# Low parts of one pair a round by an accumulating DMA, in a two-layer interaction kernel

## The chip, the cores and the metric

One Trainium2 chip; the kernel runs on 8 of its cores, each with an eighth of the batch and all of the weights. No core talks to another. The metric is the device time in microseconds (us) of the slowest core. Engines are named as in the profile: PE is TensorE (PEld its weight loads), DVE is VectorE, ACT is ScalarE, POOL is GpSimd, SP is SyncE.

## The reference, cut to what matters

```python
def _cin(x, weights, biases):            # x: (1024, 32, 64), two weights (128, h*32)
    hidden = x
    for i, (w, b) in enumerate(zip(weights, biases)):
        z = einsum('bhd,bfd->bhfd', hidden, x).reshape(B, hidden.shape[1] * F, D)
        y = relu(einsum('bcd,oc->bod', z, w) + b[None, :, None])
        if i != n_layers - 1:
            hidden, direct = y[:, :64, :], y[:, 64:, :]
        else:
            direct = y
        finals.append(direct)
    return concatenate(finals, axis=1).sum(-1)
```

Every layer multiplies its hidden fields with the 32 input fields elementwise and contracts all products with a weight matrix. It is float32 throughout.

## The kernel before, in words

A core has 128 samples x 64 positions, 8192 columns, cut into 16 chunks of 512 columns. For each chunk layer 1 has 4 tiles of products (128 rows x 512 columns, half of the symmetric products, and the squares apart), and layer 2 has 16. Two tiles make a pair, which is one step: 2 steps of layer 1 and 8 of layer 2 for each chunk. Steps stand in a fixed order, in rounds of ten: places 0 and 1 are layer 1 of the next chunk, places 2 to 9 are layer 2 of this one. The first two steps of layer 1 come before round 0, and round 15 has no places 0 and 1, so there are 160 steps. Every engine walks the same list in its own queue.

A step begins on DVE (`product`, L776), which multiplies a factor kept in PSUM (`row_ps`, `hidden_ps` or `swapped_ps`) with two tiles of `x_rot`. What follows depends on the step's kind, one letter in `KINDS`:

- N, native: PE multiplies the float32 product with float32 weights (L464), which it does in two instructions for each tile.
- P: ACT rounds the product to float32r (`zh`, `round_high`, L534), PE multiplies `zh` with the high and low parts of the weights (`high_part`, L474), POOL makes `zl = z - zh` (`subtract`, L309), and PE multiplies `zl` with the high weights (`low_part`, L485).
- V: as P, but the product goes to the single PSUM buffer `z_ps` and DVE subtracts, two steps later in its queue.

P and V are the split kinds. Their high part is 4 matmuls, their low part 2. The low part stands behind the high part in PE's queue by 1 step (V) or 3 (P), `lows_at` keeps them in the order of the steps. In a split step PE does its own high part first and then the low parts that stand there; in a native step the low parts come first. `z`, `zh` and `zl` are rings of six slots; semaphores hold DVE, ACT and POOL to them.

Between the roundings ACT has its other work, at fixed places of each round: the copy of `swapped` at place 3, the copy of the next row at 4 (`copy_row`), `relu_hidden` at 5, `relu_direct` at 7, half of `relu_top` (four small activations with their read-outs) and `copy_hidden` at 8, the other half at 9. Four chunks' squares are made together at place 3 of rounds 3, 7 and 11. SP issues all DMAs: the swaps of `hidden` after place 5, the moves of the squares and the loads of `x_rot` for a later round after place 6.

POOL has no DMA. The list `KINDS` is written by hand, ten letters for each of the 16 rounds. PE's order follows from it, from `LOW_LAG` and from `lows_at`. No planner is behind it.

Of the kernel before, what the change touches and what calls it, by code (L numbers as in the profile page):

```python
# [21 lines left out]
ALU = mybir.AluOpType  # L22
# [5 lines left out]
P = 128  # L28
# [22 lines left out]
SQ_ALONE = 2  # L51
SQ_ROWS = 3 * QUAD

POOL, DVE, NATIVE, SPLIT, ANY = "P", "V", "N", "PV", "PVN"


ORDER = "1122222222"
ORDER_FIRST = "1122222222"

KINDS = (  # L60
    "NNNPNPNNNP", "PVPNPVPPNP", "PVPNPVPPNP", "PVPNPVPNVP",
    "PVPNPPPVPN", "PVPPPPNNVP", "PVPPPPNNVP", "PVPNPPPNVP",
    "PVPNPVPPPN", "PVPNPVPPNP", "PVPPVPNVPN", "PVPNPVPPPN",
    "PVPNPVPPNP", "PVPNPPPNVP", "PPVPPVNPNP", "VVVPPVPPVN",
)

JOINED = "0100010000"

# [12 lines left out]
SUB_LAG = 2  # L81
LOW_LAG_DVE, LOW_LAG_POOL = 1, 3
LOW_LAG = {DVE: LOW_LAG_DVE, POOL: LOW_LAG_POOL}

WARM = 7

# [55 lines left out]
def lows_at():  # L142

    at, place = [[] for _ in STEPS], 0
    for s in STEPS:
        if s.kind in SPLIT:
            place = max(place, s.n + LOW_LAG[s.kind])
            at[min(place, len(STEPS) - 1)].append(s)
    return at


def joined(step):

    if step.n + 1 == len(STEPS) or step.round < 0 or JOINED[step.at] == "0" or follows(step):
        return False
    then = STEPS[step.n + 1]
    return ((step.layer, step.chunk, step.k + 1) == (then.layer, then.chunk, then.k) and DVE not in (step.kind, then.kind)
            and then.k != HIDDEN_HALF and step.n % RING < RING - 1)


# [8 lines left out]


LOWS_AT = lows_at()
assert STEPS[-1].kind == NATIVE


def wait(eng, sem, value):
# [5 lines left out]
def build(nc, x_rots, x_rows, x_own, x_first, w_first, w2, out_direct, out_top):  # L181
    with ExitStack() as ctx:
        def sb(name, shape, dt=F32):
            return ctx.enter_context(nc.sbuf_tensor(name, shape, dt))
# [11 lines left out]

        z = sb("z", [P, RING, PAIR * C])
        zh, zl = sb("zh", [P, RING, PAIR * C], F32R), sb("zl", [P, RING, PAIR * C], F32R)

        x_sq, sq = sb("x_sq", [P, C]), sb("sq", [P, C])  # L200
        sq_high, sq_low = sb("sq_high", [P, SQ_BUF, C], F32R), sb("sq_low", [P, SQ_BUF, C], F32R)
# [39 lines left out]
        s_low = {POOL: sem("s_low_pool"), DVE: sem("s_low_dve")}  # L241
        s_mmhigh = sem("s_mmhigh")
        s_mmlow = sem("s_mmlow")
        s_sq = sem("s_sq")
        s_sql = sem("s_sql")
        s_x_sq = sem("s_x_sq")
# [181 lines left out]
        def _(pe):  # L428
# [3 lines left out]
            def high_part(step):  # L432
                y = sums_of(step)
                if step.first() and (step.layer, step.chunk) == (2, 1):

                    pe.wait_ge(s_hidden_ps, hiddens(1))
                    pe.wait_ge(s_hidden, 2)
                    pe.wait_ge(s_direct, 4)
                if step.first() and step.layer == 1 and step.chunk > 1:

                    pe.wait_ge(s_hidden_ps, hiddens(min(step.chunk, HALVED) - 1))
                    pe.wait_ge(s_hidden, step.chunk)
                    pe.wait_ge(s_direct, 2 * step.chunk)
                if step.first() and step.layer == 2 and step.chunk >= Y2BUF:

                    pe.wait_ge(s_sum_top, BPC * (step.chunk - Y2BUF + 1))

                if step.layer == 2 and step.chunk == 0:
                    if step.kind == NATIVE:
                        pe.wait_ge(s_w2[w2_quarter(step)], 16)  # L450
                    else:
                        pe.wait_ge(s_w2high, w2_quarter(step) + 1)
                        pe.wait_ge(s_w2low, w2_quarter(step) + 1)
                if step.layer == 1 and step.chunk == 0:
                    pe.wait_ge(s_folded, step.k + 1)
                if step.layer == 1 and step.kind != NATIVE:
                    pe.wait_ge(s_w1high, 1)
                    pe.wait_ge(s_w1low, 1)
                if step.kind == NATIVE:
                    w = folded_w1 if step.layer == 1 else raw_w2  # L460

                    pe.wait_ge(s_prod, step.n + 1)
                    for j in range(PAIR):
                        mm = pe.matmul(y, w[:, step.k * PAIR + j, :],  # L464
                                       z[:, slot(step), j * C:(j + 1) * C], start=step.first() and j == 0,
                                       stop=step.layer == 2 and step.last() and j == PAIR - 1,
                                       skip_group_check=True)
                else:
                    wh, wl = (w1h, w1l) if step.layer == 1 else (w2h, w2l)

                    pe.wait_ge(s_high, count(step.n + 1, SPLIT))
                    for j in range(PAIR):
                        for w in (wh, wl):
                            mm = pe.matmul(y, w[:, step.k * PAIR + j, :],  # L474
                                           zh[:, slot(step), j * C:(j + 1) * C],
                                           start=step.first() and j == 0 and w is wh,
                                           stop=False, skip_group_check=True)
                mm.then_inc(s_mmhigh, 1)

            def low_part(step):  # L480
                wh = w1h if step.layer == 1 else w2h

                pe.wait_ge(s_low[step.kind], count(step.n + 1, step.kind))
                for j in range(PAIR):
                    mm = pe.matmul(sums_of(step), wh[:, step.k * PAIR + j, :],  # L485
                                   zl[:, slot(step), j * C:(j + 1) * C], start=False,
                                   stop=step.layer == 2 and step.last() and j == PAIR - 1,
                                   skip_group_check=True)
                mm.then_inc(s_mmlow, 1)

            def squares(chunk):
                if chunk == 0:
# [17 lines left out]
            for step in STEPS:  # L510
                if step.kind != NATIVE:
                    high_part(step)
                for low in LOWS_AT[step.n]:
                    low_part(low)
                    if low.layer == 1 and low.last():
                        squares(low.chunk)
                if step.kind == NATIVE:
                    high_part(step)
                    if step.layer == 1 and step.last():
                        squares(step.chunk)  # L520

        @block.scalar
        def _(act):
            def round_high(step):
# [8 lines left out]
                from_z = z_ps[:, :] if step.kind == DVE else z[:, slot(step), :]  # L533
                act.activation(zh[:, slot(step), :], from_z, ACT.Copy).then_inc(s_high, 1)  # L534

            def summed(layer, chunk):

                act.wait_ge(s_mmhigh, LAST_OF[layer, chunk].n + 1)
                wait(act, s_mmlow, count(LAST_OF[layer, chunk].n + 1, SPLIT))
                if layer == 1:  # L540
                    act.wait_ge(s_sqmm, chunk + 1)

# [110 lines left out]
            for step in STEPS[T1 // PAIR:]:  # L653
                if step.kind in SPLIT:
                    round_high(step)
                if step.round == 0 and step.at in ROUND_W2_AT:
                    round_w2(1 + ROUND_W2_AT.index(step.at))
                for half in range(2):
# [18 lines left out]
        def _(pool):  # L677
# [8 lines left out]
            def low_squares(g):  # L686
# [4 lines left out]
                                   sq_high[rows, g % SQ_BUF, :].bitcast(F32), ALU.subtract)\  # L691
                    .then_inc(s_sq_low, 1)

            def low_w2(i):
                at = slice(i * QUARTER, (i + 1) * QUARTER)

                pool.wait_ge(s_w2high, i + 1)
                pool.tensor_tensor(w2l[:, at, :], raw_w2[:, at, :], w2h[:, at, :].bitcast(F32),  # L698
                                   ALU.subtract).then_inc(s_w2low, 1)
# [23 lines left out]
            for step in STEPS[T1 // PAIR:]:  # L723
                if step.kind == POOL:
                    subtract(pool, step)
                if step.round == 0 and step.at in LOW_W2_AT:
                    low_w2(1 + LOW_W2_AT.index(step.at))
                for g in range(GROUPS_SQ):
                    if step.at == SQUARE_GROUP_AT[g > 0] and step.round == squares_round(g):
                        low_squares(g)  # L730

        @block.vector
        def _(dve):
            def z_free(step):

                if step.kind == DVE:
                    wait(dve, s_low[DVE], count(step.n, DVE))
                elif step.n >= RING:
                    used = STEPS[step.n - RING]
                    if used.kind == NATIVE:  # L740
                        dve.wait_ge(s_mmhigh, used.n + 1)
                    elif used.kind == POOL:
                        dve.wait_ge(s_low[POOL], count(used.n + 1, POOL))
# [15 lines left out]
            def product(step):  # L759
# [10 lines left out]
                factor = bass.AP(at.tensor, at.offset, [at.ap[0], [0, tiles], [1, C]])  # L770
                if step.kind == DVE:
                    to = z_ps[:, :].rearrange("p (t c) -> p t c", c=C)
                else:
                    to = z[:, slot(step):slot(step) + len(together), :]
                    to = to.rearrange("p s (t c) -> p (s t) c", c=C)
# [106 lines left out]
```

## Time and profile before

| | us |
|---|---|
| runs of the kernel before | 255.33, 275.96, 276.12 (median 275.96) |
| the profiled execution | 254.79 |
| its span, slowest core | 252.99 (all cores 251.2 to 253.0) |
| granted clock of PE, by core | 0.998 to 1.000 |

The profiled execution is read throughout. Its span runs from the first instruction to the last on the slowest core; 1.8 us lie around it. A share of busy time says how much an engine did, not whether others waited for it; that is read in the waits and in the chain.

### The profile page before, as it was taken

Reading aid. Unit: us, or ns where it says so; the run is one execution under the profiler, and the core shown is the slowest. Engines: PE = TensorE matmul, PEld = TensorE weight load, DVE = VectorE, ACT = ScalarE, POOL = GpSimd, SP = SyncE. Lnnn points to the kernel's source line nnn. Section 1 sums busy time; section 2 is a strip of 40 time slices with the busy share of each in tenths; the row PEclk is TensorE's granted clock in tenths of the full one; section 3 lists DMA queues with packets and bytes.
Section 4 is the critical chain, followed back from the end, with each engine's and each line's share of the span. In section 5 each row is a group of like instructions: output and inputs, shape, how many; then the busy total and the mean of one; then the engine's idle time right before and its main releaser. Section 6 shows DMA issues by size and latency. Waiting matters only on the chain.

```text
span 253.0 us, 3446 instructions; the slowest of 8 cores (251.2 to 253.0 us)
## 1 busy us (share of the span) xinstructions
PE 247.8 (98%) x914; PEld 172.0 (68%) x914; DVE 232.4 (92%) x226; ACT 219.4 (87%) x481; POOL 227.1 (90%) x108
## 2 busy tenths in 40 slices
PE   8999999999999999999999999999999999999994
PEld 3444566777777876776777777786777777786662
DVE  2889999799999998999999999999999999996991
ACT  2678979899898999899997989979998998978872
POOL 0659999999969999999999999995999999998890
PEclk9999999999999999999999999999999999999999
DMA  5979887979768695888849697696968777612000
GB/s 154 309 181 209 266 223 224 265 209 205 223 178 246 138 248 167 201 266 157 263 103 279 191 227 216 113 291 158 267 162 241 196 203 220 164 68 65 5 0 10
DMA packets 18644, 47.52 MB, mean 188 GB/s; under 512 B 3200, under 2 KB 3328, under 8 KB 18624
## 3 DMA queue, kind: packets, MB, share of 16 engines
q1 hardware_dynamic: 18624, 47.30, 69.6%
q14 instruction: 13, 0.11, 0.2%
q8 instruction: 7, 0.11, 0.2%
HBM read 38.54 MB, written 0.10 MB: 153 GB/s over the span
## 4 chain that ended last, share of the span: by engine, by line
PE 88%; ACT 4%; issue 3%; DVE 2%; POOL 2%; ACTq 0%; DVEq 0%; POOLq 0%
PE y L474 41%; PE y L464 21%; PE y L485 21%; PE y L509 4%; ACT zh L534 2%; DVE z L776 1%; PE y L501 1%; POOL zl L309 1%; ACT top L595 1%; ACT hidden_ps L553 1%; POOL w2l L698 0%; DVE z_ps L776 0%; ACT direct L575 0%; ACT top L603 0%; DVE sum_top L798 0%
## 5 line engine op out<-in xcount | busy, mean ns | idle before, releaser
L309 POOL TENSOR_TENSOR zl<-z,zh 128x1024 fp32r<-128x1024 f32 x89 | 211.0, 2410 | 8.7 <-ACT zh L534 8.4
L534 ACT ACTIVATE zh<-z 128x1024 fp32r<-128x1024 f32 x89 | 94.3, 1071 | 9.9 <-DVE z L776 9.6
L474 PE MATMUL y<-zh,w2h 128*128 128x512 f32 x188 | 83.6, 445 | 0.4 <-POOL w2l L698 0.4
L474 PE MATMUL y<-zh,w2l 128*128 128x512 f32 x188 | 73.6, 392 | 0.0
L776 DVE TENSOR_TENSOR z<-swapped_ps,x_rot 128x1024 f32<-128x1024 f32 x56 | 66.0, 1218 | 0.0
L464 PE MATMUL y<-z,raw_w 128*128 128x512 f32 x136 | 63.8, 592 | 0.0
L776 DVE TENSOR_TENSOR z<-hidden_ps,x_rot 128x1024 f32<-128x1024 f32 x52 | 62.5, 1217 | 1.3 <-ACT hidden_ps L553 0.7
L485 PE MATMUL y<-zl,w2h 128*128 128x512 f32 x188 | 55.9, 397 | 0.0
L474 PEld LDWEIGHTS y<-zh,w2h 128*128 128x128 f32 x188 | 35.3, 188 | 15.5 <-issue 6.8
L309 DVE TENSOR_TENSOR zl<-z_ps,zh 128x1024 fp32r<-128x1024 f32 x33 | 40.2, 1218 | 3.7 <-ACT zh L534 3.7
L474 PEld LDWEIGHTS y<-zh,w2l 128*128 128x128 f32 x188 | 35.4, 188 | 12.0 <-issue 5.5
L485 PEld LDWEIGHTS y<-zl,w2h 128*128 128x128 f32 x188 | 35.2, 188 | 9.4 <-issue 1.4
L464 PEld LDWEIGHTS y<-z,raw_w 128*128 128x128 f32 x136 | 25.6, 189 | 20.1 <-issue 17.5
L534 ACT ACTIVATE zh<-z_ps 128x1024 fp32r<-128x1024 f32 x33 | 34.2, 1038 | 3.9 <-DVE z_ps L776 3.5
L595 ACT ACTIVATE top<-y,raw_w 128x64 f32<-128x64 f32 x120 | 36.2, 324 | 0.3
L595 ACT ACTIVATION_READ_ACCUMULATOR top<-y,raw_w 128x1 f32 x120 | 25.9, 216 | 0.0
L776 DVE TENSOR_TENSOR z<-row_ps,x_rot 128x1024 f32<-128x1024 f32 x19 | 23.2, 1219 | 2.2 <-ACT row_ps L611 0.9
L474 PE MATMUL y<-zh,w1h 128*128 128x512 f32 x56 | 23.6, 422 | 0.3 <-ACT zh L534 0.3
L474 PE MATMUL y<-zh,w1l 128*128 128x512 f32 x56 | 21.9, 391 | 0.0
L776 DVE TENSOR_TENSOR z_ps<-hidden_ps,x_rot 128x1024 f32<-128x1024 f32 x12 | 14.7, 1226 | 2.5 <-ACT hidden_ps L567 2.4
L776 DVE TENSOR_TENSOR z_ps<-row_ps,x_rot 128x1024 f32<-128x1024 f32 x13 | 16.0, 1227 | 0.1
L575 ACT ACTIVATE direct<-y,raw_w 64x256 f32<-64x256 f32 x32 | 15.1, 471 | 0.8
(40 smaller groups left out, 174.8 us busy)
## 6 DMA issues: line engine op xcount, KB each, us to landing
x_rot<-x_rots SPq DMA_DIRECT2D x60, 512.0 KB, 8.2
x_row<-x_rows SPq DMA_DIRECT2D x15, 256.0 KB, 3.8
swapped<-hidden SPq DMA_DIRECT2D x32, 64.0 KB, 2.1
swapped<-hidden SPq DMA_DIRECT2D x16, 128.0 KB, 2.4
sq_parts<-sq_high SPq DMA_DIRECT2D x28, 64.0 KB, 2.0
hidden<-hidden SPq DMA_DIRECT2D x13, 128.0 KB, 2.6
raw_w<-w SPq DMA_DIRECT2D x4, 256.0 KB, 9.9
sq_parts<-sq_low SPq DMA_DIRECT2D x14, 64.0 KB, 1.9
```

The lines of the kernel that those rows point to most:

```text
L309: eng.tensor_tensor(zl[:, slot(step), :], from_z, zh[:, slot(step), :].bitcast(F32), ALU.subtract).then_inc(s_low[step.kind], 1)
L464: mm = pe.matmul(y, w[:, step.k * PAIR + j, :], z[:, slot(step), j * C:(j + 1) * C], start=step.first() and j == 0, stop=step.layer == 2 a ...
L474: mm = pe.matmul(y, w[:, step.k * PAIR + j, :], zh[:, slot(step), j * C:(j + 1) * C], start=step.first() and j == 0 and w is wh, stop=Fals ...
L485: mm = pe.matmul(sums_of(step), wh[:, step.k * PAIR + j, :], zl[:, slot(step), j * C:(j + 1) * C], start=False, stop=step.layer == 2 and s ...
L501: pe.matmul(sums_of_first(chunk), wq[:, int(chunk >= SQ_ALONE), :], sq_parts[:, chunk % SQ_BUF, :], start=False, stop=True, skip_group_che ...
L509: pe.matmul(y2[:, Y2BUF - 1, :], zeros[:, :], nothing, start=True, stop=True)
L534: act.activation(zh[:, slot(step), :], from_z, ACT.Copy).then_inc(s_high, 1)
L553: act.activation(hidden_ps[half * HID:(half + 1) * HID, :], y[0:HID, :], ACT.Relu, bias=bias_of(1, slice(0, HID))).then_inc(s_hidden_ps, 1)
L575: act.activation(direct[half * HID:(half + 1) * HID, :], y[HID:P, half * C // 2:(half + 1) * C // 2], ACT.Relu, bias=bias_of(1, slice(HID, ...
L595: act.activation(top[:, cols], y2[:, chunk % Y2BUF, cols], ACT.Relu, bias=bias_of(2, slice(0, P)), accum_out=sum_top[:, n:n + 1]).then_inc ...
L776: dve.tensor_tensor(to, factor, x_rot[:, b, g * PAIR:g * PAIR + tiles, :], ALU.mult).then_inc(s_prod, len(together))
```

## The change: what it does

In rounds 2 to 13 the pair at place 3 becomes a new kind, A. Its product goes to a buffer of its own in SBUF, `z_acc`. ACT rounds and negates it into `z_neg` (`round_negated`), so that `z_neg = -zh`. PE makes the high part from `z_neg` and negated copies of two tiles' weights, `w2_neg`, which ACT makes once at place 9 of round 1 (`negate_w2`). Then POOL issues a DMA that adds `z_acc` onto `z_neg`, which gives `z - zh` in place (`accumulate`); the DMA moves 512 KB. PE makes the low part from it seven steps after the high part (`LOW_LAG_ACCUM`), at place 0 of the next round. There is one `z_acc` and one `z_neg`. DVE waits for the low part of the A pair before (`s_mmacc`) when it comes to the next A product, and so does ACT with its negation. POOL waits for PE's high part (`s_mmhigh`) before it issues.

Elsewhere the letters of these rounds are set anew: in all, N goes from 36 to 30, P from 89 to 83, V stays 35, A is 12. (Two letters of round 15 are not used, and two native steps stand before round 0.)

```diff
-POOL, DVE, NATIVE, SPLIT, ANY = "P", "V", "N", "PV", "PVN"
+POOL, DVE, NATIVE, ACCUM, SPLIT, ANY = "P", "V", "N", "A", "PV", "PVNA"
...
 KINDS = (
-    "NNNPNPNNNP", "PVPNPVPPNP", "PVPNPVPPNP", "PVPNPVPNVP",
-    "PVPNPPPVPN", "PVPPPPNNVP", "PVPPPPNNVP", "PVPNPPPNVP",
-    "PVPNPVPPPN", "PVPNPVPPNP", "PVPPVPNVPN", "PVPNPVPPPN",
-    "PVPNPVPPNP", "PVPNPPPNVP", "PPVPPVNPNP", "VVVPPVPPVN",
+    "NNNPNPNNNP", "PVPNPVPPNP", "PVPAPVNPNP", "PVPAPVPNVP",
+    "PVPAPPPVPN", "PVPAPPNNVP", "PVPAPPPNVP", "PVPAPNPNVP",
+    "PVPAPVPPPN", "PVPAPVNPNP", "PVPAVPNVPP", "PVPAPVPNPN",
+    "PVPAPVPPNP", "PVPAPNPNVP", "PPVPPVNPNP", "VVVPPVPPVN",
 )
+ACCUM_K, NEGATE_ROUND, NEGATE_AT = 1, 1, 9
...
+LOW_LAG_ACCUM = 7
...
+        if s.kind == ACCUM:
+            at[s.n + LOW_LAG_ACCUM].append(s)
...
+                elif step.kind == ACCUM:
+                    pe.wait_ge(s_negated, 2)
+                    pe.wait_ge(s_acc_high, count(step.n + 1, ACCUM))
+                    for j in range(PAIR):
+                        for part in range(2):
+                            mm = pe.matmul(y, w2_neg[:, part, j, :], z_neg[:, j * C:(j + 1) * C],
+                                           start=False, stop=False, skip_group_check=True)
...
+            def low_part_accumulated(step):
+
+                pe.wait_ge(s_acc_low, 16 * count(step.n + 1, ACCUM))
+                for j in range(PAIR):
+                    mm = pe.matmul(sums_of(step), w2h[:, step.k * PAIR + j, :], z_neg[:, j * C:(j + 1) * C],
+                                   start=False, stop=False, skip_group_check=True)
+                mm.then_inc(s_mmacc, 1)
...
+            def round_negated(step):
+
+                act.wait_ge(s_prod, step.n + 1)
+                wait(act, s_mmacc, count(step.n, ACCUM))
+                act.activation(z_neg[:, :], z_acc[:, :], ACT.Copy, scale=-1.0).then_inc(s_acc_high, 1)
+
+            def negate_w2():
+                at = slice(ACCUM_K * PAIR, (ACCUM_K + 1) * PAIR)
+
+                act.wait_ge(s_w2low, 1)
+                for part, w in enumerate((w2h, w2l)):
+                    act.activation(w2_neg[:, part, :, :], w[:, at, :].bitcast(F32), ACT.Copy, scale=-1.0)\
+                       .then_inc(s_negated, 1)
...
+            def accumulate(step):
+
+                pool.wait_ge(s_acc_high, count(step.n + 1, ACCUM))
+                pool.wait_ge(s_mmhigh, step.n + 1)
+                pool.dma_start(z_neg[:, :].bitcast(F32), z_acc[:, :], accum_op=ALU.add)\
+                    .then_inc(s_acc_low, 16)
...
                 if step.kind == DVE:
                     wait(dve, s_low[DVE], count(step.n, DVE))
+                elif step.kind == ACCUM:
+                    wait(dve, s_mmacc, count(step.n, ACCUM))
```

## Rows read from the trace of the kernel before

**Rows 1.** The page, part 1: busy us (share) and instructions of each engine
```profile
PE 247.0 (98%) x914; PEld 171.7 (68%) x914; DVE 232.1 (92%) x226; ACT 219.2 (87%) x481; POOL 227.1 (90%) x108
```

**Rows 2.** The page, part 4: the chain that ended last, by engine
```profile
PE 81%; POOL 5%; DMA 4%; ACT 4%; issue 3%; DVE 2%; SPq 1%; ACTq 0%; DVEq 0%; POOLq 0%
```

**Rows 3.** Chain of waits, rounds 6 and 7: start us, us, engine, tile, line
```profile
119.19 0.45 PE y L485 x2
119.65 2.72 PE y L474 x12
...
123.96 1.72 PE y L464 x4
```

**Rows 4.** Waits from 46.9 or 61.6 us; busy in 61.55:223.10: PE, PEld, DVE, ACT, POOL
```profile
ACT zh L534 <- DVE z L776: 7.5, 8, 1.3
DVE zl L309 <- ACT zh L534: 3.7, 8, 1.3
DVE z L776 <- POOL zl L309: 1.3, 3, 0.7
PEld y L474 <- ACT zh L534: 0.2, 1, 0.2
...
61.55:223.10 161.55, 161.55 (x631) 118.24 (x630) 157.74 (x147) 150.43 (x338) 156.00 (x68) 1.00 0.71 206
```

**Rows 5.** Timeline of PE: the fourth matmul that opens rounds 3, 8, 9, 14
```profile
61.16 0.39 PE L474 MATMUL y<-zh,w1l 128*128 128x512 f32 x1
...
134.81 0.39 PE L474 MATMUL y<-zh,w1l 128*128 128x512 f32 x1
...
148.97 0.40 PE L474 MATMUL y<-zh,w1l 128*128 128x512 f32 x1
...
222.71 0.39 PE L474 MATMUL y<-zh,w1l 128*128 128x512 f32 x1
```

**Rows 6.** Timeline of DVE, round 8 from place 3
```profile
132.96 1.21 DVE L776 TENSOR_TENSOR z<-hidden_ps,x_rot 128x1024 f32<-128x1024 f32 x1
134.09 1.21 DVE L309 TENSOR_TENSOR zl<-z_ps,zh 128x1024 fp32r<-128x1024 f32 x1
135.22 1.21 DVE L776 TENSOR_TENSOR z<-hidden_ps,x_rot 128x1024 f32<-128x1024 f32 x1
```

**Rows 7.** Timeline of ACT, round 8 from place 4 to (9,0)
```profile
136.47 1.06 ACT L534 ACTIVATE zh<-z 128x1024 fp32r<-128x1024 f32 x1 [1.29 <-DVE z L776]
...
139.43 2.00 ACT L534 ACTIVATE zh<-z 128x1024 fp32r<-128x1024 f32 x2
141.45 0.97 ACT L575 ACTIVATE direct<-y,raw_w 64x256 f32<-64x256 f32 x2
142.44 1.06 ACT L534 ACTIVATE zh<-z 128x1024 fp32r<-128x1024 f32 x1
...
144.71 0.61 ACT L567 ACTIVATE hidden_ps<-hidden 128x512 f32<-128x512 f32 x1
...
146.39 1.09 ACT L534 ACTIVATE zh<-z 128x1024 fp32r<-128x1024 f32 x1
```

**Rows 8.** Timelines of ACT and PE, (15,8), where PE waited for the rounding
```profile
243.92 1.03 ACT L534 ACTIVATE zh<-z_ps 128x1024 fp32r<-128x1024 f32 x1 [1.33 <-DVE z_ps L776]
...
245.80 0.40 PE L474 MATMUL y<-zh,w2l 128*128 128x512 f32 x1
```

**Rows 9.** Groups by line: busy us, mean ns of one, idle before
```profile
L309 POOL TENSOR_TENSOR zl<-z,zh 128x1024 fp32r<-128x1024 f32 x89 | 211.0, 2404 | 8.7 <-ACT zh L534 8.4
L534 ACT ACTIVATE zh<-z 128x1024 fp32r<-128x1024 f32 x89 | 94.2, 1071 | 10.2 <-DVE z L776 9.9
L575 ACT ACTIVATE direct<-y,raw_w 64x256 f32<-64x256 f32 x32 | 15.1, 472 | 0.8
```

**Rows 10.** Timeline of SP's queue, round 8: one issue of a DMA
```profile
139.55 0.51 SPq L360 DMA_DIRECT2D hidden<-hidden  x1
```

**Rows 11.** DMA issues: KB each and median us to landing; last, x_rot's min/median/max
```profile
x_rot<-x_rots SPq DMA_DIRECT2D x60, 512.0 KB, 8.1
swapped<-hidden SPq DMA_DIRECT2D x16, 128.0 KB, 2.4
...
DMA to landing us min/median/max: 4.5/8.1/11.1
```

More of the change, by code:

```diff
@@ L156, in joined @@
     then = STEPS[step.n + 1]
-    return ((step.layer, step.chunk, step.k + 1) == (then.layer, then.chunk, then.k) and DVE not in (step.kind, then.kind)
+    return ((step.layer, step.chunk, step.k + 1) == (then.layer, then.chunk, then.k) and not {DVE, ACCUM} & {step.kind, then.kind}
             and then.k != HIDDEN_HALF and step.n % RING < RING - 1)
@@ L172 @@
 assert STEPS[-1].kind == NATIVE
+assert all((s.layer, s.k) == (2, ACCUM_K) for s in STEPS if s.kind == ACCUM)
 def wait(eng, sem, value):
@@ L198, in build @@
         zh, zl = sb("zh", [P, RING, PAIR * C], F32R), sb("zl", [P, RING, PAIR * C], F32R)
+        z_acc, z_neg = sb("z_acc", [P, PAIR * C]), sb("z_neg", [P, PAIR * C], F32R)
+        w2_neg = sb("w2_neg", [P, 2, PAIR, SIZE], F32R)
         x_sq, sq = sb("x_sq", [P, C]), sb("sq", [P, C])
@@ L243, in build @@
         s_mmlow = sem("s_mmlow")
+        s_negated = sem("s_negated")
+        s_acc_high = sem("s_acc_high")
+        s_acc_low = sem("s_acc_low")
+        s_mmacc = sem("s_mmacc")
         s_sq = sem("s_sq")
@@ L513, in _ @@
                 for low in LOWS_AT[step.n]:
+                    if low.kind == ACCUM:
+                        low_part_accumulated(low)
+                        continue
                     low_part(low)
@@ L539, in summed @@
                 wait(act, s_mmlow, count(LAST_OF[layer, chunk].n + 1, SPLIT))
+                if layer == 2:
+                    wait(act, s_mmacc, count(LAST_OF[layer, chunk].n + 1, ACCUM))
                 if layer == 1:
@@ L655, in _ @@
                     round_high(step)
+                if step.kind == ACCUM:
+                    round_negated(step)
+                if (step.round, step.at) == (NEGATE_ROUND, NEGATE_AT):
+                    negate_w2()
                 if step.round == 0 and step.at in ROUND_W2_AT:
@@ L725, in _ @@
                     subtract(pool, step)
+                if step.kind == ACCUM:
+                    accumulate(step)
                 if step.round == 0 and step.at in LOW_W2_AT:
@@ L772, in product @@
                     to = z_ps[:, :].rearrange("p (t c) -> p t c", c=C)
+                elif step.kind == ACCUM:
+                    to = z_acc[:, :].rearrange("p (t c) -> p t c", c=C)
                 else:
```

## The prediction, made before the changed kernel ran

> **What bounds the kernel now.** I start with the busy shares: PE is at 98%, and DVE, POOL and ACT are all near 90% [rows 1]. Shares alone don't settle it, so the chain of waits comes next: 81% of it is PE, and over the middle of the run it is matmul after matmul [rows 2, 3]. In that stretch PE never waits for a result for long; DVE and ACT are the ones that wait, for POOL and for each other [rows 4]. So PE sets the pace, and the others live on a small lead over it. The question for this change is whether its new waits eat that lead.
>
> I write (r,p) for place p of round r, and T(r) for the moment when the high part of (r,0) is done on PE. T is read in the timeline of PE: the fourth of the matmuls on w1 that open a round. T(3) is 61.55, T(8) 135.20, T(9) 149.37 and T(14) 223.10 us [rows 5]. The eleven rounds from T(3) to T(14) take 161.55 us, 14.69 each; round 8 takes 14.17.
>
> The leads, in round 8. DVE starts the product of (8,3) at 132.96, that is 2.24 us before T(8), and from there runs product, subtraction, product without a gap; ACT waited 1.29 us for (8,4) and its rounding ends at 137.53, T(8)+2.33 [rows 6, 7]. From there ACT runs gapless through all it has in its queue up to the rounding of (9,0), which ends at 147.48: 9.95 us [rows 7]. PE closes (9,0) 1.89 us later. Where PE really waited for a rounding, in the last round, it closed the high part 1.25 us after the rounding's end [rows 8]. So ACT's true lead at (9,0) is 1.89 - 1.25 = 0.64 us. That is thin, and the rest hangs on it.
>
> **The change, part by part.**
>
> *Fewer native pairs.* N goes from 36 to 30 of the written kinds, P from 89 to 83, and 12 are A. A native pair holds PE for 1.72 us; twelve split matmuls take 2.72, so six take 1.36 [rows 3]. An A pair has six, as P has. PE gains 6 x 0.36 = 2.2 us. If PE stayed the bound the time would be 254.8 - 2.2 = 252.6.
>
> *POOL.* Six subtractions of 2.41 us fewer [rows 9], against twelve DMA issues. No POOL issue is in the trace. From below the nearest row is an issue by SP, 0.51 us [rows 10]; from above a whole subtraction, 2.41. I take 1 us, nearer to the issue: 6 x 2.41 = 14.5 us less and 12 us more, no net cost. POOL also waits there for PE's high part of (r,3), with the subtraction of (r,4) or (r,5) behind it in its queue. Its input comes about T+5.05 (below), so up to 1 us of issue after T+4.05 delays nobody. At 2.41 us, the rounds with six P (4, 6, 8, 12) would need 16.9 us of POOL, 0.6 over the period found below: 2.4 us in all, for the range.
>
> *ACT.* One A costs one negating activation, priced as a rounding from SBUF, 1.07 us and 0.95 in a gapless run [rows 9]. Roundings rise by six, 5.7 us, to 156.1 of ACT's 161.55 us (it is busy 150.43 now [rows 4]). So ACT would still just fit if nothing else held it. The two negations of w2 at (1,9) lie between the nearest small activations, 0.47 and 0.61 us [rows 7, 9]; at 0.4 each when gapless that is 0.8 us ahead of (2,0). PE's short waits for ACT fall at such places [rows 4], so I count all of it.
>
> *The new wait of DVE.* This is the step that decides. z_acc is one buffer, and the product of (r,3) waits until PE has done the low part of the A before. LOW_LAG_ACCUM is 7, so that low part stands at (r,0), after its high part. It is two matmuls, 0.45 us [rows 3], so the wait ends at T(r)+0.45. Before, DVE started that product at T-2.24. Now it starts at T+0.48 (0.03 us of handing over), 2.72 us later, with everything behind it on DVE's queue. Followed link by link in round 8: DVE start to the rounding of (8,4), 4.57 us [rows 6, 7], gives T+5.05; ACT's gapless stretch, 9.95, gives T+15.0 for the rounding of (9,0); and PE's closing 1.25 gives T(9) = T(8)+16.25. The swapped copy and the negation (end at T+2.8) hide in ACT's wait for (8,4). PE's own work is no shorter way: it closes (8,4) at T+6.3 and has five high parts, four low parts and a native pair left, 8.1 us at the rates above, so it would close (9,0) at T+14.4.
>
> This is a loop, and it closes once a round: low part of A, DVE, ACT, high part of (r+1,0), next low part. DVE needs 13.9 us from (r,3) to the next (r,3) in a round with two V, so it is back in time to wait again.
>
> The other rounds differ by what ACT has between places 4 and 10. Rounds 4, 6, 8 and 12 have the same five roundings: 16.25 each. Round 3 adds the grouped squares after place 3, about 0.4: 16.7. Round 10 has a V at 4 and at 7, so DVE's subtraction stands in front of product 7, and ACT waits about 1.3 for it: 17.6. Rounds 5, 7, 9, 11 and 13 have four roundings there, but ACT then catches up with DVE's products at place 7 or 8, which come every 1.13 us, so that only 0.4 to 0.65 of the 0.95 is saved: 15.85, 15.8, 15.6, 15.85, 15.6. The eleven add up to 178.0 us, against 161.55: **16.5 us more**. The gain of the native pairs is swallowed, since PE isn't the bound in these rounds.
>
> *The DMA.* It is issued at about T+4.05 (negation T+2.8, plus 1.25 for the high part) plus 1 us, and wanted at T+16.25: 11 to 12 us. No accumulating DMA is in the trace. 128 KB from SBUF to SBUF land in a median of 2.4 us; 512 KB from HBM land in 8.1, 11.1 at most [rows 11]. It reads two tiles for one written, so I bound it by 2.4 and by twice 8.1. I take 8: it is hidden by 3 us or more. Were it 16.2, the loop would be 4.05+1+16.2 = 21.3 us, 5 more in each of eleven rounds.
>
> The Trainium skill, DMA: Bandwidth & Descriptors, in the section on the anatomy of one software-issued DMA, fits such a transfer as about 2.0 us plus its bytes at 436 GB/s, which would be 3.2 us here, an estimate; the sum stays, and late landing is less likely. No run here shows it yet. The same skill, SBUF — State Buffer, on who interferes with whom, speaks against such a DMA: VectorE in a two-port mode keeps GpSimd from writing its descriptors. The trace bears no sign of that between these engines: POOL's subtraction keeps its mean of 2.41 us beside a DVE that is 92% busy [rows 1, 9].
>
> *Sum.* 254.8 (profiled time; the span is 252.99) + 16.5 + 0.8 + 0.4 for the thin lead with which rounds 14 and 15 start = **272.5 us**. That base lies beside the lowest run, 255.33, and 21 us under the median shown, 275.96, which two runs near 276 set. My ratio is 272.5/254.8 = 1.07.
>
> **The rivals.**
> 1. *PE stays the bound.* The lead absorbs the wait. For it: DVE is 92% busy, and ACT's work would fit. With ACT out of the way round 8 takes the 14.4 us of PE's own way, 0.2 over now; so 252.6 to 256, and 259 if half a microsecond a round is lost. Against it: the lead at (9,0) is 0.64 us, the delay 2.72, and ACT's stretch is gapless already. Chance 0.11.
> 2. *The DMA lands late*, or POOL's issue blocks. It decides from 12 us of landing time. Price up to 5 us a round, so 275 to 325. Chance 0.13.
> 3. *The change gains over 2%.* It would need PE to lose waits that it doesn't have [rows 4]: 249 or less. Chance 0.02.
>
> **How the numbers follow.** The forecast has 0.74; its own range is 266 to 278 (the loop off by 0.3 to 0.6 us eleven times, POOL's 2.4). The range of 8 in 10 takes that in, what lies a little under it, and the near part of rival 2: 262 to 284. About 2% can be told from no change. Faster 0.02; within 2% (up to 259.9) 0.11; slower 0.87.
>
> **What would show it.** In the profile after: DVE's product of (r,3) idle before it, released by PE's low part; its start about 0.5 us after T(r), not 2.2 before; PE's share down to about 92%, with waits for zh at (r,4) and (r+1,0); rounds of 16.2 us where there were 14.7; roundings in ACT in an unbroken row from (r,4) to (r+1,0). Wrong if PE stays at 98%, if DVE's wait is released by the DMA, or if PE's wait in front of the low part of A lasts longer than that for zh.

## The result, and the profile after

The changed kernel is slower: 1.084 times the kernel before, 95% interval 1.077 to 1.091. I had 1.07. The profiled execution took 277.17 us, where 272.5 was forecast, and one more run took 276.36. The median of the first four runs is 286.71 us (277.17 to 287.55), above the range of 262 to 284: in three of them two cores of one die ran at a granted clock near 0.89, for which the forecast, built on a base of 254.8 without it, had no term, and such runs are left out of the ratio and of every ratio below.

The page, part 1, of the changed kernel (busy us, share, instructions), and its chain by engine:

```profile
PE 259.4 (94%) x926; PEld 170.5 (62%) x926; DVE 232.1 (84%) x226; ACT 226.1 (82%) x489; POOL 224.2 (81%) x114
...
PE 45%; ACT 22%; issue 9%; DVE 9%; POOL 8%; DMA 5%; SPq 1%; ACTq 0%; DVEq 0%; POOLq 0%
```

Against [rows 1] DVE has the same 232.1 us of work in a longer span, and PE is no longer nearly the whole chain, as it was in [rows 2]: ACT and DVE have entered it. The waits say where. Who waited for whom, whole span; columns are total us, times, longest:

```profile
DVE z_acc L840 <- PE y L515: 26.7, 11, 4.0
PEld y L494 <- ACT zh L565: 20.9, 45, 1.1
...
ACT z_neg L571 <- DVE z_acc L840: 15.3, 11, 2.5
POOL z_neg L749 <- PE y L505: 9.5, 9, 1.7
...
ACT hidden_ps L614 <- DMA hidden<-hidden: 2.0, 3, 0.9
```

The first row is the new wait: eleven times, once in each round from 3 to 13, DVE stood in front of the A product until PE had done the low part of the A before (L515). The second row is PE waiting for roundings, 20.9 us over the whole span. Before it was 2.0 over the whole span, of which 0.2 in its middle [rows 4]:

```profile
PEld y L474 <- ACT zh L534: 2.0, 7, 0.4
```

The last row is one I had not priced.

Round 8 shows the loop link by link. Timelines of the changed kernel, by start and us: PE's last matmul of (8,0) with the low part of A behind it, then DVE, then ACT, then PE at (9,0):

```profile
143.74 0.39 PE L494 MATMUL y<-zh,w1l 128*128 128x512 f32 x1
143.96 0.61 PE L515 MATMUL y<-z_neg,w2h 128*128 128x512 f32 x2
...
144.62 1.22 DVE L840 TENSOR_TENSOR z_acc<-hidden_ps,x_rot 128x1024 f32<-128x1024 f32 x1 [2.03 <-PE y L515]
145.76 1.21 DVE L322 TENSOR_TENSOR zl<-z_ps,zh 128x1024 fp32r<-128x1024 f32 x1
146.89 1.21 DVE L840 TENSOR_TENSOR z<-hidden_ps,x_rot 128x1024 f32<-128x1024 f32 x1
...
145.88 1.07 ACT L571 ACTIVATE z_neg<-z_acc 128x1024 fp32r<-128x1024 f32 x1 [1.18 <-DVE z_acc L840]
...
148.14 1.06 ACT L565 ACTIVATE zh<-z 128x1024 fp32r<-128x1024 f32 x1 [0.71 <-DVE z L840]
...
158.04 1.09 ACT L565 ACTIVATE zh<-z 128x1024 fp32r<-128x1024 f32 x1
...
160.04 0.40 PE L494 MATMUL y<-zh,w1l 128*128 128x512 f32 x1
```

T(8) is 143.74 + 0.39 = 144.13. DVE starts at T+0.49 (worked out: T+0.48; before: T-2.24 [rows 5, 6]). The rounding of (8,4) ends at 149.20, T+5.07 (T+5.05; before T+2.33 [rows 7]). That of (9,0) ends at 159.13, T+15.0 (T+15.0), and PE closes (9,0) at 160.44, T+16.3 (T+16.25).

### The profile page after: what moved, and what is told of

Read it like the earlier page. It is cut to its first block, busy times and chain, and to the rows that moved or that the text cites. A ratio compares the mean times of both kernels' runs of the same rounds, so it can differ in the third digit from the quotient of the medians.

```text
span 275.4 us, 3508 instructions; the slowest of 8 cores (272.4 to 275.4 us)
## 1 busy us (share of the span) xinstructions
PE 259.4 (94%) x926; PEld 170.5 (62%) x926; DVE 232.1 (84%) x226; ACT 226.1 (82%) x489; POOL 224.2 (81%) x114
## 4 chain that ended last, share of the span: by engine, by line
PE 45%; ACT 22%; issue 9%; DVE 9%; POOL 8%; DMA 5%; SPq 1%; ACTq 0%; DVEq 0%; POOLq 0%
PE y L494 19%; PE y L505 11%; ACT zh L565 10%; PE y L477 7%; POOL zl L322 6%; ACT top L642 5%; PE y L486 4%; DMA x_rot<-x_rots 4%; DVE z L840 3%; DVE z_acc L840 3%; ACT z_neg L571 2%; PE y L515 2%; ACT direct L622 2%; DMA hidden<-hidden 2%; DVE z_ps L840 1%
## 5 line engine op out<-in xcount | busy, mean ns | idle before, releaser
L322 POOL TENSOR_TENSOR zl<-z,zh 128x1024 fp32r<-128x1024 f32 x83 | 200.3, 2482 | 20.0 <-ACT zh L565 19.7
L565 ACT ACTIVATE zh<-z 128x1024 fp32r<-128x1024 f32 x83 | 88.2, 1068 | 8.4 <-DVE z L840 8.1
L494 PE MATMUL y<-zh,w2l 128*128 128x512 f32 x176 | 69.1, 393 | 0.0
L505 PE MATMUL y<-zl,w2h 128*128 128x512 f32 x176 | 52.7, 398 | 0.0
L477 PE MATMUL y<-z,raw_w 128*128 128x512 f32 x112 | 52.4, 592 | 0.0
L494 PEld LDWEIGHTS y<-zh,w2h 128*128 128x128 f32 x176 | 33.0, 188 | 30.8 <-ACT zh L565 20.9
L840 DVE TENSOR_TENSOR z<-hidden_ps,x_rot 128x1024 f32<-128x1024 f32 x40 | 47.9, 1217 | 0.0
L840 DVE TENSOR_TENSOR z_acc<-hidden_ps,x_rot 128x1024 f32<-128x1024 f32 x12 | 14.7, 1225 | 26.7 <-PE y L515 26.7
L477 PEld LDWEIGHTS y<-z,raw_w 128*128 128x128 f32 x112 | 21.1, 189 | 16.4 <-issue 14.2
L571 ACT ACTIVATE z_neg<-z_acc 128x1024 fp32r<-128x1024 f32 x12 | 12.8, 1065 | 15.3 <-DVE z_acc L840 15.3
L749 POOL DMA_DIRECT2D z_neg<-z_acc x12 | 10.6, 887 | 13.9 <-PE y L505 9.5
```

The source lines that it names most:

```text
L322: eng.tensor_tensor(zl[:, slot(step), :], from_z, zh[:, slot(step), :].bitcast(F32), ALU.subtract).then_inc(s_low[step.kind], 1)
L477: mm = pe.matmul(y, w[:, step.k * PAIR + j, :], z[:, slot(step), j * C:(j + 1) * C], start=step.first() and j == 0, stop=step.layer == 2 a ...
L494: mm = pe.matmul(y, w[:, step.k * PAIR + j, :], zh[:, slot(step), j * C:(j + 1) * C], start=step.first() and j == 0 and w is wh, stop=Fals ...
L505: mm = pe.matmul(sums_of(step), wh[:, step.k * PAIR + j, :], zl[:, slot(step), j * C:(j + 1) * C], start=False, stop=step.layer == 2 and s ...
L571: act.activation(z_neg[:, :], z_acc[:, :], ACT.Copy, scale=-1.0).then_inc(s_acc_high, 1)
L749: pool.dma_start(z_neg[:, :].bitcast(F32), z_acc[:, :], accum_op=ALU.add)\
```

## The experiments

Ratios are to the kernel before, on the same chip, with 95% intervals.

**Two z_acc and two z_neg buffers.**

```diff
-        z_acc, z_neg = sb("z_acc", [P, PAIR * C]), sb("z_neg", [P, PAIR * C], F32R)
+        z_acc, z_neg = sb("z_acc", [P, 2, PAIR * C]), sb("z_neg", [P, 2, PAIR * C], F32R)
...
-                    wait(dve, s_mmacc, count(step.n, ACCUM))
+                    wait(dve, s_mmacc, count(step.n, ACCUM) - 1)
```

> The changed kernel with two z_acc and two z_neg buffers, used in turn, so that DVE and ACT wait for the low part of the A pair two rounds back. Theory (the loop through the single buffer): DVE starts the product of (r,3) over 2 us before T(r) again, its 26.7 us of waits for PE's low part go to 0, and the time falls to PE's own bound, 252.6 to 256 us, ratio to the kernel before 0.99 to 1.005. Rival 1 (ACT's six more roundings fill its queue, buffers or not): stays above 265. Rival 2 (the accumulating DMA and POOL's wait cost the time): stays near 277 us, since both are unchanged.

Measured: 1.054 (1.052 to 1.057), 268.7 us. DVE's wait for PE is gone from the profile, and 8 of the 22 us with it, but I had expected all of them. The time isn't near 277, as the second rival had it. It is in the range of the first (above 265, for ACT's six more roundings); this run alone can't exclude it, and the runs with less or no DMA below leave it 1.4% at most. What stands in the profile instead, the waits of core 7, the slowest, and from core 0's list of DMA issues the median us to landing:

```profile
ACT hidden L607 <- PE y L505: 7.7, 8, 1.8
ACT hidden_ps L614 <- DMA hidden<-hidden: 7.2, 8, 1.6
POOL z_neg L749 <- PE y L505: 6.7, 9, 1.8
```

```profile
z_neg<-z_acc POOLq DMA_DIRECT2D x12, 512.0 KB, 5.3
hidden<-hidden SPq DMA_DIRECT2D x13, 128.0 KB, 4.1
```

The accumulating DMA lands in 5.3 us (5.3 to 5.8 by core), in time for PE. But `hidden<-hidden`, the small copy that SP issues after place 5 and `copy_hidden` on ACT needs at place 8, takes 4.1 us; on the same core it took 2.3 before (over the cores 4.1 to 4.7, and 2.2 to 2.6 before). ACT waits for it, and behind ACT's wait stand the next roundings.

**Two z_acc buffers, one z_neg.** As above, with z_neg and ACT's wait as in the changed kernel.

> The changed kernel with two z_acc buffers and still one z_neg: DVE's wait is gone, ACT's negation still waits for the low part of the A before, at T(r)+0.45. Theory: the costly wait is DVE's, since product 4 and the subtraction stand behind it; ACT's own wait ends at T+0.45, negation T+1.5, swapped copy T+2.1, rounding of (r,4) T+3.1, where it was T+2.3 before and T+5.05 in the changed kernel; (r+1,0) is rounded at T+13.1, a period of 14.3 to 14.6 us. Time 254 to 258 us, ratio 1.00 to 1.01. If ACT's wait is the one that counts (rival), above 268 us.

Measured: 1.058 (1.054 to 1.061). Next to two of both, one z_neg costs hardly anything (ACT waits 4.0 us in all for PE there): of the two waits that the single buffers bring, DVE's is the one that costs. The level, 269.2 us, is the one that I had given to the rival (above 268), but not for its reason. ACT waits 9.2 us for `hidden<-hidden`, as above.

**The low part of A earlier.** `LOW_LAG_ACCUM` 5, and 4, with single buffers.

> The changed kernel with LOW_LAG_ACCUM 5 for 7, single buffers: PE's low part of A stands at (r,8). Theory: the buffer comes free near T(r)+12, about when DVE wants it in a round of 14.4 us, so DVE waits little; the DMA lands 5.6 us after the high part of A, PE at (r,8) comes 6.5 us or more after it, so PE doesn't wait. Time 252.6 to 257 us, ratio 0.99 to 1.01. Rival 1 (ACT's load): above 265. Rival 2 (DMA and POOL): near 277.

> LOW_LAG_ACCUM 4, single buffers: the low part stands at (r,7), PE comes there about 5.7 us after the high part of A, and the DMA has landed 5.6 us after it. Theory: DVE's wait is gone wholly, and PE waits 0 to 0.7 us a round for the DMA instead: 253 to 261 us, ratio 0.99 to 1.025, slower than with 5. If the DMA's landing did not matter, as fast as with 5.

Measured: 1.047 (1.044 to 1.050) with 5, and 1.078 (1.072 to 1.084) with 4. Waits with 5:

```profile
ACT hidden_ps L614 <- DMA hidden<-hidden: 10.2, 7, 2.7
PEld y L515 <- DMA z_neg<-z_acc: 3.8, 3, 1.9
DVE z_acc L840 <- PE y L515: 0.5, 1, 0.5
```

and with 4:

```profile
PEld y L515 <- DMA z_neg<-z_acc: 20.3, 11, 3.9
```

One number took DVE's wait from 26.7 us to 0.5, without a second buffer. The edit opens the loop and changes nothing else, and it is worth 10 us net, though ACT's wait for `hidden<-hidden` grows from 2.0 to 10.2 us. The 252.6 to 257 us that I expected was missed again; 266.7 is what the first rival had (above 265). With 4 the order of events is what I had expected, DVE free and PE waiting for the landing, but the price was far higher: PE waited 20.3 us in eleven rounds, not up to 0.7 each. The landing was 5.6 us in the median, 7.5 at most, counted from an issue that itself comes half a microsecond or more after the high part. And with the loop gone PE comes earlier than the 5.7 us that I had read off the longer rounds: 4.3 to 5.2 us after the high part in rounds 3 to 7. Part of the price may be PE's clock, which was granted at 0.975 on this core and at 0.981 on three others; that is not parted.

**Only 32 KB in the DMA, and no DMA at all,** both with two buffers.

```diff
-                pool.dma_start(z_neg[:, step.round % 2, :].bitcast(F32), z_acc[:, step.round % 2, :], accum_op=ALU.add)\
+                pool.dma_start(z_neg[:, step.round % 2, 0:64].bitcast(F32), z_acc[:, step.round % 2, 0:64], accum_op=ALU.add)\
```

> Two z_acc and two z_neg buffers, and the accumulating DMA adds only the first 64 of 1024 columns (32 KB for 512 KB), so the other columns of A's low part are wrong; POOL's waits and its twelve issues stay. With whole DMAs this form ran at 1.054 of the kernel before, and ACT waited 7.2 us for hidden<-hidden, whose landing had gone from 2.3 to over 4 us. Theory (the transfer's traffic delays the small copy that ACT waits for): hidden<-hidden lands in 2.4 us or less again, ACT's wait for it under 1 us, 258 to 263 us, ratio 1.015 to 1.035. Rival (POOL's wait and issue, or ACT's six more roundings): stays above 266 us.

> The same with the DMA left out wholly, so A's low part is wrong; POOL still waits for PE's high part but issues nothing, 0.88 us less each time. If POOL's issue is cheap, within 1 us of the form with small DMAs. If POOL's time counts (its low parts are late for PE in rounds 3, 4 and 11), 3 to 8 us faster than that form, 253 to 258 us.

Measured: 1.026 (1.024 to 1.028) and 1.014 (1.012 to 1.017). With the small DMA:

```profile
z_neg<-z_acc POOLq DMA_DIRECT2D x12, 32.0 KB, 2.9
hidden<-hidden SPq DMA_DIRECT2D x13, 128.0 KB, 2.3
```

So with two buffers the 512 KB cost 1.054 - 1.026 = 2.8% or 7 us, and `hidden<-hidden` is back at 2.3 us. POOL's twelve issues, 0.88 us each, with what is left of the transfer, cost 1.2% or 3 us more, in rounds 3, 4 and 11 above all (15.85, 16.1 and 16.2 us with them; 15.3, 14.9 and 15.1 without). Round 4 has six subtractions, rounds 3 and 11 the grouped squares; rounds 6, 8 and 12, with six subtractions too, don't change. The gain is 3 us, at the lower end of the 3 to 8 expected, and 258.8 us lies just above the 253 to 258. The last 1.4%, 3.6 us, is there without any transfer, and it is the most that ACT's six more roundings can have cost.

**The changed kernel without the DMA,** single buffers and lag 7.

> The changed kernel, single buffers and lag 7, with the DMA left out (A's low part is wrong). Theory of two causes: the loop through z_acc stays and holds the rounds at what I worked out, 178 us for the eleven, so 270 to 274 us, ratio 1.06 to 1.075, and the scatter between cores goes. If the transfer were the chief cause: below 262 us.

Measured: 1.072 (1.070 to 1.074), 273.5 us. This is the forecast's own case, a loop and a transfer that hinders nobody. Rounds 3 to 13, each from T(r) to T(r+1), in us (T is read as in [rows 5], from PE's fourth opening matmul):

| | 3 | 4 | 5 | 6 | 7 | 8 | 9 | 10 | 11 | 12 | 13 | sum |
|---|---|---|---|---|---|---|---|---|---|---|---|---|
| before | 15.1 | 14.6 | 14.65 | 14.6 | 14.65 | 14.2 | 14.7 | 15.1 | 14.2 | 14.7 | 15.1 | 161.6 |
| worked out | 16.7 | 16.25 | 15.85 | 16.25 | 15.8 | 16.25 | 15.6 | 17.6 | 15.85 | 16.25 | 15.6 | 178.0 |
| without DMA (core 0) | 17.1 | 16.35 | 15.85 | 16.35 | 15.8 | 16.3 | 15.7 | 18.1 | 16.2 | 16.2 | 15.8 | 179.8 |
| changed (core 4) | 17.1 | 16.6 | 15.8 | 16.3 | 16.15 | 16.3 | 16.7 | 19.0 | 16.9 | 16.2 | 15.8 | 182.9 |
| changed (core 5) | 17.1 | 16.6 | 15.8 | 16.4 | 16.2 | 16.3 | 16.3 | 18.1 | 16.25 | 16.2 | 15.8 | 181.1 |

Without the DMA the rounds come out alike on all eight cores: their sums lie between 179.6 and 179.9. With it they scatter: 181.1 to 182.9.

**A shorter ACT.** The changed kernel with one activation for each half of `relu_top`, without its sums.

> The changed kernel with relu_top made by one activation a half instead of four with read-outs, without its sums (they stay zero): about 1.6 us less of ACT a round, between places 8 and 10. Theory (ACT's gapless stretch is a link of the loop): each of the eleven rounds loses 1.2 to 1.6 us, until PE's own way of 14.4 us or the late hidden<-hidden binds: 259 to 264 us, ratio 1.015 to 1.035. Rival (ACT is only a bystander of the loop, PE or POOL closes it): above 273 us.

Measured: 1.054 (1.051 to 1.058), 268.7 us: 7 to 8 us faster, half of the 13 to 18 expected. ACT is a link of the loop, since its work taken away shortens the rounds (round 8 is 15.4 us, for 16.3). But its work is not the only thing between T(r) and T(r+1): DVE still waits 19.4 us, PE follows its products one by one, and ACT, being earlier, waits 8.6 us for `hidden<-hidden`. PE's own way of 14.4 us for round 8, which I gave as the next bound, was not reached, and I leave open what of the missing microsecond is whose.

**The DMA issued later.** Two buffers each, the whole DMA, issued at place 7, low part 11 steps behind; then the same with PE's low parts of layer 1 and the squares ahead of A's high part.

```diff
-                if step.kind == ACCUM:
-                    accumulate(step)
+                if step.at == ACCUM_ISSUE_AT and STEPS[step.n - 4].kind == ACCUM:
+                    accumulate(STEPS[step.n - 4])
```

> Two z_acc and two z_neg buffers, the whole 512 KB accumulate, but POOL issues it at place 7 instead of 3 and PE's low part stands 11 steps behind the high part instead of 7 (one landing semaphore for each buffer). Same traffic, another time. Theory (the transfer at place 3 runs into hidden<-hidden, which SP issues after place 5): that copy lands in 2.5 us or less, ACT's wait for it is under 1 us, and the time is at most that of the form with small DMAs: 256 to 262 us, ratio 1.005 to 1.03. Rival (any extra traffic in a round costs as much, wherever it runs): 266 to 269 us as with two buffers and the issue at place 3.

> The same, and at the A step PE does the layer-1 low parts and squares first and A's high part after them, as it did with a native pair there. In the form without the DMA, ACT's relu_hidden waited 0.4 to 1.8 us a round for those sums, which come 0.9 us later behind A's high part. Theory: these waits shrink and the form gains 1 to 3 us on the one before: 254 to 260 us, ratio 0.995 to 1.02. Rival (ACT's own load of six more roundings is what is left): no gain over it.

Measured: 1.048 (1.045 to 1.051) and 1.035 (1.031 to 1.039). Later is hardly better than at place 3 (1.054): 267.4 us lies in the rival's range and not in that of my theory. The wait has moved to other places. Waits of the first of the two on its slowest core, and the landings of its accumulating DMAs there:

```profile
PEld y L516 <- DMA z_neg<-z_acc: 6.5, 3, 2.7
...
ACT hidden_ps L615 <- DMA hidden<-hidden: 4.6, 4, 2.0
...
DMA to landing us min/median/max: 4.9/6.0/11.5
```

At place 7 the transfer runs beside the loads of `x_rot`, 2 MB a round, and lands up to 11.5 us after its issue, too late for PE in three rounds even with eleven steps of lag. Neither of the two places tried was free. PE's clock has a part in it that I can't part: five of the eight cores were granted 0.992 or 0.993 over the run. The order of PE's work brought 1.4%, 3.5 us, a little more than the 1 to 3 expected, on a level that was missed. This is the fastest form with A that computes the whole reference, and it is still 3.5% slower than the kernel before.

**The letters alone,** P for every A.

> The changed kernel's letters with P where A stood: no A, no accumulating DMA, no z_acc; w2 is still negated once. POOL has 95 subtractions, six more than before. Theory: rounds 4, 6, 8 and 12 have seven P and need 16.6 to 16.9 us of POOL against 14.3 of PE; some of it is made up in other rounds: 257 to 266 us, ratio 1.01 to 1.045, so the changed kernel (1.084) loses even to the plain form that it was to relieve. Rival: if POOL weren't near its limit, 253 to 256 us.

Measured: 1.042 (1.037 to 1.047), from two runs, 264.5 and 266.8 us. The time is in the range. On core 7 rounds 4, 7 and 11 lose most, 1.6, 2.3 and 2.5 us; rounds 6, 8 and 12, which I had named beside 4, lose 0.5 at most. PE and DVE wait for POOL's low parts:

```profile
DVE z L840 <- POOL zl L322: 10.8, 10, 2.3
PEld y L505 <- POOL zl L322: 10.2, 11, 2.4
```

In the changed kernel PE waits 1.5 us for POOL's low parts. But its rounds are longer, so this doesn't show what A relieves. With two buffers, where the loop is open, the same wait is 4.7 us, and 4.9 with only 32 KB in the DMA, so A does spare POOL something. Plain subtractions in its place cost 11 us, A costs 21. Both are dearer than the letters before, with their six more native pairs.

**Traffic alone, on the kernel before.**

```diff
+                    sp.wait_ge(s_prod, step.n + 1)
+                    sp.dma_start(spare[:, 1, :], spare[:, 0, :]).then_inc(s_spare, 16)
```

> The kernel before, as it is, with one more transfer a round: in rounds 2 to 13 SP copies 512 KB from one spare SBUF tile to another (plain, no adding), issued when the product of place 5 is done, about 2 us ahead of hidden<-hidden, and nobody waits for it. Theory (traffic alone delays the small copy ACT waits for): hidden<-hidden lands in 3.5 to 4.5 us where it took 2.3, ACT shows waits for it, and the kernel before, untouched otherwise, gets slower by 1 to 6 us, ratio 1.005 to 1.025. Rival (the slowdown needs the adding DMA, POOL's issue or the tight ACT of the changed kernel): hidden<-hidden under 2.8 us and a ratio under 1.003.

Measured: 257.44 and 259.56 us, against 254.5 to 255.4 of the kernel before, so 2 to 5 us more. Two runs are too few for an interval. The list of DMA issues and the waits on core 0:

```profile
spare<-spare SPq DMA_DIRECT2D x12, 512.0 KB, 5.7
hidden<-hidden SPq DMA_DIRECT2D x13, 128.0 KB, 4.1
```

```profile
ACT hidden_ps L576 <- DMA hidden<-hidden: 5.7, 5, 2.0
```

A plain copy that nobody waits for does the same as the accumulating one: the small copy goes from 2.3 to 4.1 us on this core, 2.6 to 4.5 on the others, and ACT waits. It needs neither the adding nor POOL's queue. Rounds 3 to 13 took 162.5 to 165.7 us on the eight cores, and 161.55 to 161.6 on every core before.

**The order, without the DMA.** Two buffers, no DMA, layer-1 low parts ahead of A's high part.

> Two buffers each, no DMA (A's low part is wrong), and at the A step PE does the layer-1 low parts and squares before A's high part. Without the reordering this form ran at 1.014, with ACT's relu_hidden waiting 9 us in all for those sums. Theory (the rest of the loss is that order): 1 to 3 us faster, ratio 1.000 to 1.010. Rival (ACT's six more roundings are the rest): 1.012 or more.

Measured: there is no ratio for it. On cores 0 to 3, granted 0.997 to 1.000 of the clock, rounds 3 to 13 took 165.2 us, against 164.7 to 165.1 in the form without the reordering. No gain, as the rival had it. The waits on core 2 tell more; first without, then with it:

```profile
ACT hidden L606 <- PE y L505: 8.0, 10, 1.8
POOL zl L322 <- PE y L486: 3.2, 6, 0.9
```

```profile
POOL zl L322 <- PE y L486: 14.2, 8, 2.8
ACT hidden L606 <- PE y L505: 3.2, 4, 1.2
```

ACT gets the sums earlier, as meant. But POOL waits in place 3 for A's high part, which comes later now, with its subtractions behind it: 14.2 us for 3.2. Where POOL asks for it at place 7 only, the same reordering gained 1.4%. So one wait was traded for another, and the run doesn't settle what the last 1.4% of the form without DMA is: these two waits and ACT's six roundings are candidates, and none of them is shown to be it.

## Why the prediction was right and where it was wrong

- *PE bounds before, and the native pairs give back 2.2 us.* It never showed in the whole time; no form with fewer native pairs was faster than the kernel before. In single rounds it did. Rounds 8 and 12 have one native pair less each, 0.36 us by the forecast: round 12 took 14.3 us with the letters alone, for 14.7 before, and round 8 took 13.8 on four cores of the form with the late issue and the changed order, for 14.2.
- *DVE's new wait closes a loop, 16.5 us.* Borne out in place and in size. Without the DMA the eleven rounds take 179.7 us on average of the cores, 178.0 worked out; of the 1.7 us missed 0.5 is round 10 (18.1 for 17.6) and 0.35 each rounds 3 and 11. The changed kernel with lag 5, which opens the loop, drops from 1.084 to 1.047.
- *The accumulating DMA is hidden.* This is the step that failed: the sum has nothing for the transfer. I asked only whether PE would wait for its landing, and took 8 us out of 2.4 to 16.2; it was 5.2, and indeed nobody waited for it. (The 3.2 us that the prediction worked out beside its sum, as an estimate, is 2 us too low here.) What I didn't ask is what else is in flight at that time. 512 KB put in front of `hidden<-hidden` takes that copy's median landing from 2.2 to 2.6 us, by core, to 3.0 to 4.0, and to about 4 or more in the forms with a free DVE and the issue at place 3, and ACT waits for it. In the changed kernel the whole DMA costs the difference to its form without: 1.084 against 1.072, 3 us. POOL's issues lie in that too, and on the slowest core some of PE's clock (below). The issues and us to landing, slowest core, first before, then in the changed kernel:

```profile
hidden<-hidden SPq DMA_DIRECT2D x13, 128.0 KB, 2.3
```

```profile
z_neg<-z_acc POOLq DMA_DIRECT2D x12, 512.0 KB, 5.2
...
hidden<-hidden SPq DMA_DIRECT2D x13, 128.0 KB, 3.4
```

On the other seven cores, at full clock, the eleven rounds are 1.4 to 3.2 us longer with it, 1.9 on average. Outside the loop the transfer weighs more, 7 us (1.054 against 1.026). That slack in the loop had hidden part of it is my reading; no run shows it.
- *POOL's issue, 1 us.* It took 0.88, and the transfers landed in time with DVE 84% busy, so nothing blocked it as the second rival had feared. In the loop's long rounds it was free as far as the table shows: rounds 3, 8 and 12 take the same with and without the DMA. It cost 3 us in the forms without the loop.
- *ACT.* The negation took 1.07 us, as a rounding does. T(3) came 0.6 us later than before on the slowest cores, and 0.7 on the average of all eight, where I had 0.8; the two negations of w2 lie in it. After T(14) it took 30.4 us, for 29.9: the 0.4 of the forecast.
- *The clock of PE.* Not in the forecast. On core 4, the slowest, rounds 10 and 11 took 19.0 and 16.9 us where cores at full clock took 18.1 and 16.25: 1.5 us. The windows of that core (us; busy PE, PEld, DVE, ACT, POOL; granted clock; DMA share; GB/s):

```profile
192.00:194.00 2.00, 1.06 (x4) 0.54 (x4) 1.01 (x2) 2.00 (x10) 2.00 (x1) 1.00 1.04 343
194.00:196.00 2.00, 1.91 (x5) 1.56 (x6) 0.00 (x0) 1.80 (x2) 2.00 (x2) 0.52 1.07 260
196.00:198.00 2.00, 2.00 (x7) 1.63 (x6) 0.98 (x1) 0.00 (x0) 2.00 (x2) 0.63 0.97 389
```

After a stretch in which PE was busy for 1.06 of 2 us, its granted clock went from full, 2.4 GHz, to about half, 1.2 GHz, for 3.4 us. Cores 0, 1 and 5 have the same stretch, with PE busy for 0.98 to 1.03 of 2 us, and kept the full clock, so what made it fall on core 4 stays open. That these 1.5 us are the clock's is read from the trace; no run held the clock. Traffic alone can take as long: core 1 kept the full clock, and its eleven rounds took 182.9 us as well.

The sum, by its own terms: 277.17 - 254.79 = 22.4 us, of which 0.6 ahead of T(3), 21.3 in the eleven rounds and 0.5 after. The 21.3 are 16.5 as worked out, 1.7 by which the loop was longer, and 3.1 of traffic and clock on the slowest core. The rivals: PE did not stay the bound, the DMA did not land late, nothing was gained. The rival that the DMA lands late asked about the transfer itself, and missed the copy beside it. My belief that opening the loop would bring back the whole time (252.6 to 256) was wrong by 13 us in the first experiment, and is the larger error: with the loop open, the transfer (7 us), the issues (3) and what the form without DMA has left (3.6) come to the front.

## What to carry to other kernels

A buffer of one that is freed by a late consumer ties the producer to it: write down when the producer starts now, relative to that consumer, and when it would start then, and follow the difference to the next thin lead. A lag of 5 steps for 7 was worth 10 us here. A DMA that lands in time isn't hidden yet: list what other transfers are in flight beside it, and who waits for the smallest of them.

## What the runs showed of the hardware

- A 512 KB transfer within SBUF lands in 4.5 to 6.1 us (medians by core) as a plain copy issued by SP, and in 5.1 to 5.6 in the changed kernel as an adding one issued by POOL. The adding one isn't clearly dearer; the two were issued at different places of the round. A 32 KB adding one lands in 2.2 to 3.0.
- It lengthens the landing of a 128 KB copy issued 1.5 to 2.7 us after it, by the same engine or by another, on core 0 from 2.3 to 4.1 us with the plain copy. The Trainium skill, DMA: Bandwidth & Descriptors, in the section on issuing engines not being separate queues, says that transfers issued from different engines run on the same 16 DMA engines and interleave. The longer landings fit that; no trace here shows which engine carried which packet.
- An issue on POOL takes 0.88 us, a SyncE issue 0.51 [rows 10]. POOL's subtractions went from a mean of 2404 to 2482 ns with the DMAs among them. It is 2403 in the changed kernel without the DMA, and 2408 with SP's 512 KB copies, so it goes with POOL's issues and not with the traffic. Part of it is an overlap of two rows: a subtraction behind an issue starts 0.27 us before the issue's row ends.
